# Edge attributes straight into the matmul operand, their weighting on ScalarE, and a new order of VectorE's steps in a graph convolution

### What is the reference?

```python
def reference(x, src, dst, edge_attr_32, edge_weight, W, b):
    h = jnp.maximum(_layernorm(x, axis=-1), 0.0)
    msg_x = edge_weight[:, None] * h[dst]
    agg = jax.ops.segment_sum(msg_x, src, num_segments=6250)
    msg_e = edge_weight[:, None] * edge_attr_32
    agg_e = jax.ops.segment_sum(msg_e, src, num_segments=6250)
    return x + jnp.concatenate([agg, agg_e], axis=1) @ W + b
```

### What does the change do?

- `ea_s` is gone. The edge attributes of a group are loaded into the columns 64 to 95 of each of the 6 chunks of `X_s`, which has five slots in place of two. A chunk of `X_s` is 97 columns wide, so the 32 attributes of an edge lie alone.
- `make_X` loses its product with the weights and its wait for the matmuls of two groups before (that wait stands in `make_S` now). ScalarE's `scale` covers 96 columns in place of 64.
- VectorE's order within a step is another: the three `make_LW` come early, `add_O` of the second window sum goes to the start of the next step, the first behind `make_S`.
- The ends of the parts are found on 64 rows in place of 128, the groups are spread over the steps by a table (here one a step, as before), and the loops of later passes, which these inputs do not take, are written out. The waits of TensorE, ScalarE and GpSimd keep their order.

```diff
-    HALF_NG = NG // 2
+    HALF_NG = -(-NG // 2)
+    NG2 = 2 * HALF_NG
+    PARTS = 2 * TURNS
+    GROUP_STEPS = TURNS * STEPS + 2
...
-        dst_r = sb("dst_r", [P, PE_EDGES // 4], I32)
+        dst_r = sb("dst_r", [PARTS, PE_EDGES // 2], I32)
...
-        ea_s = sb("ea_s", [P, STEPS, CH, D], F32)
-        X_s = sb("X_s", [P, 2, CH, KS], F32)
+        X_s = sb("X_s", [P, STEPS, CH, KS], F32)
...
-        def scatters(n, s):
...
+        group_of_step = {g * GROUP_STEPS // NG: g for g in range(NG)}
+
+        def group_at(n, s):
+
+            return group_of_step.get(n * STEPS + s)
...
-                sp.dma_start(ea_s[:, s], edge_attr[bass.ds(e0, GROUP), :].rearrange("(p k) d -> p k d", p=P)).then_inc(edges_in[s], 16)
+                sp.dma_start(X_s[:, s, :, WIN_S:ONE], edge_attr[bass.ds(e0, GROUP), :].rearrange("(p k) d -> p k d", p=P)).then_inc(edges_in[s], 16)
...
-            def scale(g, es, xs):
+            def scale(g):
+                xs = g % STEPS
                 act.wait_ge(X_set, g + 1)
                 for k in range(CH):
-                    last = act.activation(X_s[:, xs, k, 0:WIN_S], X_s[:, xs, k, 0:WIN_S], ACT.Copy, scale=w_s[:, es, k:k + 1])
+                    last = act.activation(X_s[:, xs, k, 0:ONE], X_s[:, xs, k, 0:ONE], ACT.Copy, scale=w_s[:, g % STEPS, k:k + 1])
                 last.then_inc(XW_set, 1)
...
-            def make_X(g, n, es, xs):
-                dve.wait_ge(edges_in[es], (n + 1) * 80)
+            def make_X(g):
+                es, xs = g % STEPS, g % 2
+                dve.wait_ge(edges_in[es], (g // STEPS + 1) * 80)
+                dve.tensor_tensor(q_s[:, xs, :], dst_g[:, es, :], base[:, bass.ds(g + TURNS, 1)].to_broadcast([P, CH]), ALU.subtract).then_inc(q_set, 1)
+                dve.wait_ge(q_set, g + 1)
+                dve.tensor_tensor(X_s[:, es, :, 0:WIN_S], ramp[:, 0:WIN_S].unsqueeze(1).to_broadcast([P, CH, WIN_S]),
+                                  q_s[:, xs, :].unsqueeze(2).to_broadcast([P, CH, WIN_S]), ALU.is_equal).then_inc(X_set, 1)
+
+            def make_S(g):
+                es, xs = g % STEPS, g % 2
                 after(dve, Ms_ready, g * 2 - 2)
-                dve.tensor_tensor(q_s[:, xs, :], dst_g[:, es, :], base[:, bass.ds(g + TURNS, 1)].to_broadcast([P, CH]), ALU.subtract).then_inc(q_set, 1)
-                dve.tensor_tensor(X_s[:, xs, :, WIN_S:ONE], ea_s[:, es], w_s[:, es, :].unsqueeze(2).to_broadcast([P, CH, D]), ALU.mult)
-                dve.wait_ge(q_set, g + 1)
-                dve.tensor_tensor(X_s[:, xs, :, 0:WIN_S], ramp[:, 0:WIN_S].unsqueeze(1).to_broadcast([P, CH, WIN_S]),
-                                  q_s[:, xs, :].unsqueeze(2).to_broadcast([P, CH, WIN_S]), ALU.is_equal).then_inc(X_set, 1)
-
-            def make_S(g, es, xs):
                 dve.tensor_tensor(S_s[:, xs], src_bc[:, es, :].rearrange("p (k j) -> p k j", k=CH),
                                   src_s[:, es, :].unsqueeze(2).to_broadcast([P, CH, P]), ALU.is_equal).then_inc(S_set, 1)
...
-                    j, t, k = PER * s, n * STEPS + s, RC * s
-                    if s and scatters(n, s - 1):
-                        make_index(n, s - 1)
-                    elif s == 0 and two:
-                        make_index(n - 1, STEPS - 1)
+                    j, k, before_g, after_g = PER * s, RC * s, group_at(n, s - 1), group_at(n, s + 1)
+                    if s and two:
+                        add_O(n, j - 2)
+                    elif before:
+                        add_O(n - 1, NB - 2)
+                    if before_g is not None:
+                        make_index(before_g)
                     if routes:
                         make_OH(n, par, k + 1)
                     if two:
@@ -860,42 +850,42 @@
                         add_O(n, j - 1)
                     elif before:
                         add_O(n - 1, NB - 1)
+                    if two:
+                        make_LW(n, par, j + 1)
                     if routes:
                         make_OH(n, par, k + 2)
+                    if after_g is not None:
+                        make_X(after_g)
+                    if two:
+                        make_LW(n, par, j + 2)
+                    if routes:
+                        make_OH(n, par, k + 3)
                     if prep and s == 0:
-                        places(n + 1, 1 - par, half + par + 1)
+                        places(n + 1, 1 - par)
                         make_H(n + 1)
                     if prep and s == 1:
                         pieces_rest(n + 1, 1 - par)
                     if prep and s == 3:
                         pieces_3(n + 1, 1 - par)
+                    if after_g is not None:
+                        make_S(after_g)
                     if two:
-                        make_LW(n, par, j + 1)
-                    if scatters(n, s + 1):
-                        make_X(t + 1, n + (s == STEPS - 1), (s + 1) % STEPS, (par + s + 1) % 2)
-                    if routes:
-                        make_OH(n, par, k + 3)
+                        add_O(n, j)
                     if prep and s in (1, 2, 3):
                         pick(n + 1, s - 1)
-                    if two:
-                        add_O(n, j)
-                        make_LW(n, par, j + 2)
-                    if scatters(n, s + 1):
-                        make_S(t + 1, (s + 1) % STEPS, (par + s + 1) % 2)
                     if prep and s == STEPS - 1:
                         make_pos(n + 1, 1 - par)
-                    if two:
-                        add_O(n, j + 1)
                     if routes and s < STEPS - 1:
                         make_OH(n, par, k + RC)
                     elif prep:
                         make_OH(n + 1, 1 - par, 0)
-                    if fixed and n == TURNS and in_main[0] and s == 0:
+                    if n == TURNS and in_main[0] and s == 0:
                         top_rank()
-                    if fixed and n == TURNS and in_main[0] and s == 2:
+                    if n == TURNS and in_main[0] and s == 2:
                         count_passes()
 
             def drain():
+                add_O(TURNS, NB - 2)
                 add_O(TURNS, NB - 1)
 
...
-                    last = pe.matmul(Ms_ps[0:KS, c * P:(c + 1) * P], X_s[:, (par + s) % 2, k0 + c, :], S_s[:, (par + s) % 2, k0 + c, :], start=True, stop=True)
+                    last = pe.matmul(Ms_ps[0:KS, c * P:(c + 1) * P], X_s[:, g % STEPS, k0 + c, :], S_s[:, g % 2, k0 + c, :], start=True, stop=True)
```

More of the change, by code:

```diff
@@ L296, in gnn_kernel, with one_pass @@
                   *((s, NB * (TURNS + 1)) for s in (LW_set, Mr_ready, Mr_set, O_ready, O_added))]
-        def scatters(n, s):
-            return not isinstance(n, int) or n * STEPS + s < NG
+        group_of_step = {g * GROUP_STEPS // NG: g for g in range(NG)}
+        def group_at(n, s):
+            return group_of_step.get(n * STEPS + s)
         def after(eng, s, value):
-            if not isinstance(value, int) or value > 0:
+            if value > 0:
                 eng.wait_ge(s, value)
-        def one_pass(eng, head, turn, drain, written_out):
+        def one_pass(eng, head, turn, drain):
             head()
[L309 to L320, removed]
+            for n in range(TURNS + 1):
+                turn(n, n % 2)
             drain()
@@ L374, in clear_table, with load_group @@
                 sp.dma_start(flat, zeros[:].unsqueeze(1).to_broadcast([P, 8, ZCOL])).then_inc(table_set[r], 16)
-            def load_group(s, group):
-                last = isinstance(group, int) and group == NG - 1
+            def load_group(group):
+                s = group % STEPS
+                last = group == NG - 1
                 e0 = E - GROUP if last else group * GROUP + E0
@@ L419, in _, with turn @@
             sp.wait_ge(by_chunk_out, 16)
[L421 to L424, removed]
+            def turn(n, par):
                 for s in range(STEPS):
-                    if s == 0 and not (fixed and n > TURNS - 3):
+                    if s == 0 and n < TURNS - 2:
                         sp.wait_ge(pay_set, n + 1)
-                        sp.sem_inc(slot_taken, 1)
                         load_redges(par, n + 2)
-                    if s == 1:
-                        if not (fixed and n < 2):
+                    if s == 1 and n < TURNS:
+                        if n >= 2:
                             sp.wait_ge(O_ready, n * NB)
-                            sp.sem_inc(slot_taken, 1)
                         load_rwindow(par, n)
[L435 to L439, removed]
+                    g = group_at(n, s)
+                    if g is not None and g + STEPS < NG:
+                        sp.wait_ge(index_set, g + 1)
+                        load_group(g + STEPS)
+                        load_window(g + STEPS)
             def one(main):
@@ L533, in keep_slots @@
                 act.wait_ge(R_ready, n * PE_CH + RC * (gi + 1))
-                if gi == 0 and not (isinstance(n, int) and n < 2):
```

(96 more changed lines are left out.)

123 lines of the change are left out of this document (59 added, 64 removed).

### Where does the old version spend its time?

One profiled execution on the slowest core, in us unless ns is written; L12 is line 12 of the kernel. 1 busy time (PEld: TensorE's weight loads), 2 busy tenths in 40 slices (PEclk: granted clock), 3 DMA queues, 4 the chain that ended last, 5 costly groups with the idle time before them and its releaser, 6 DMA issues.

```text
span 2084.0 us, 44336 instructions
## 1 busy us (share of the span) xinstructions
PE 1737.4 (83%) x14437; PEld 1543.3 (74%) x14437; DVE 1766.5 (85%) x4539; ACT 1089.2 (52%) x2581; POOL 1655.2 (79%) x997
## 2 busy tenths in 40 slices
PE   2588888888888888888889888888888888888871
PEld 1477777777777777777778777777787777777761
DVE  5588898888988988888888888988988889888755
ACT  2365555555555555555555555555555555555520
POOL 4188888888888888888888888888888888888881
PEclk8799999999999999999999999999999999999975
DMA  8655555555555555555555555555555555555437
GB/s 230 212 100 86 82 89 80 83 92 84 92 83 82 91 78 89 87 82 87 87 82 77 91 83 83 91 86 82 91 78 85 91 84 93 83 76 83 57 36 255
DMA packets 302227, 196.94 MB, mean 95 GB/s; under 512 B 111012, under 2 KB 268981, under 8 KB 301480
## 3 DMA queue, kind: packets, MB, share of 16 engines
q0 software_dynamic: 139968, 63.11, 32.5%
q1 hardware_dynamic: 160396, 126.30, 22.3%
q10 hardware_dynamic: 1626, 4.59, 0.7%
HBM read 114.20 MB, written 80.31 MB: 93 GB/s over the span
## 4 chain that ended last, share of the span: by engine, by line
PE 53%; DVE 19%; DMA 9%; issue 9%; POOL 5%; SPq 1%; ACT 1%; POOLq 0%; DVEq 0%; ACTq 0%
PE Mr_ps L1062 15%; PE Or_ps L1072 13%; DVE area_x L832 8%; DMA table<-area_g,index 8%; PE R_ps L1039 8%; PE Ys_ps L1014 7%; PE Ms_ps L1004 6%; POOL table L658 5%; PE TC_ps L1053 3%; DVE OH L818 2%; DVE xb_sb L840 2%; DVE area_x L823 2%; DVE rank L804 1%; DVE area_g L760 1%; DMA area_g<-table 1%
## 5 line engine op out<-in xcount | busy, mean ns | idle before, releaser
L658 POOL DMA_INDIRECT table<-area_g,index x972 | 1634.2, 1681 | 373.3 <-issue 225.0
L1062 PE MATMUL Mr_ps<-area_x 125*128 125x128 f32 x3136 | 472.4, 290 | 207.4 <-DVE area_x L832 202.8
L1062 PEld LDWEIGHTS Mr_ps<-area_x 125*128 125x128 f32 x3136 | 391.9, 193 | 304.7 <-DVE area_x L832 291.5
L840 DVE TENSOR_TENSOR xb_sb<-xb_sb,Or_ps 128x384 f32<-128x384 f32 (+1 forms) x480 | 281.8, 587 | 230.5 <-PE Or_ps L1072 226.7
L1072 PE MATMUL Or_ps<-G_r,area_x 128*128 128x128 f32 x3136 | 446.4, 281 | 16.7 <-DVE xb_sb L840 16.7
L832 DVE SCALAR_TENSOR_TENSOR area_x<-ramp,area_x 125x128 f32<-125x128 f32 x1568 | 451.9, 346 | 0.0
L1039 PE MATMUL R_ps<-OH,pay 128*101 128x512 bf16 (+1 forms) x1920 | 439.4, 337 | 3.2 <-DVE OH L818 2.4
L550 ACT COPY area_x<-Mr_ps 128x384 f32<-128x384 f32 (+1 forms) x480 | 244.6, 510 | 340.0 <-PE Mr_ps L1062 330.0
L1072 PEld LDWEIGHTS Or_ps<-G_r,area_x 128*128 128x128 f32 x3136 | 393.5, 194 | 19.2 <-issue 19.2
L818 DVE TENSOR_SCALAR OH<-wide,pos,valid 128x1226 bf16<-128x1226 f16 x640 | 390.2, 610 | 0.1
L521 ACT COPY area_g<-Ys_ps 128x387 f32<-128x387 f32 x324 | 156.5, 483 | 384.6 <-DMA table<-area_g,index 271.0
(11 more groups left out here) (114 smaller groups left out, 1009.3 us busy)
## 6 DMA issues: line engine op xcount, KB each, us to landing
src_bc<-src_by_chunk_rows SPq DMA_DIRECT2D x162, 384.0 KB
ea_s<-in_edge_attr_dram SPq DMA_DIRECT2D x162, 96.0 KB
table<-area_g,index POOLq DMA_INDIRECT x972, 3.5
ea_r<-in_edge_attr_dram SPq DMA_DIRECT2D x32, 320.0 KB
table<-zeros SPq DMA_DIRECT2D x3, 3136.0 KB, 15.7
G_s<-g_rows SPq DMA_DIRECT2D x162, 32.0 KB, 3.5
area_h<-table SPq DMA_DIRECT2D x7, 448.0 KB, 9.5
area_x<-table SPq DMA_DIRECT2D x7, 448.0 KB, 10.9
```

The costliest lines, as they stand in the source:

```text
L658: pool.indirect_dma_start(tables[r], bass.IndirectOffsetOnAxis(index[:, s, k:k + 1], 0), rows[:, s, k, 0:F], None, bounds_check=bound, oob ...
L840: dve.tensor_tensor(xb_sb[:, h0:h0 + k, :], xb_sb[:, h0:h0 + k, :], Or_ps[:, 0:k * P].rearrange("p (k c) -> p k c", c=P), ALU.add).then_in ...
L1062: last = pe.matmul(Mr_ps[:, i * P:(i + 1) * P], XT[0:SLOTS, (par + s) % 2, h0 + i - HIS[s], 0:P], LW[0:SLOTS, (par + 1 + j) % 2, i, :], st ...
```

### How long did it take before?

| | before |
|---|---|
| median of 3 runs | 2080.41 us (2080.15 to 2085.38) |
| profiled execution, and its span | 2085.82 us, 2084.0 us |
| TensorE busy (matmuls) | 1737.4 us (83%) |
| VectorE busy | 1766.5 us (85%) |
| ScalarE busy | 1089.2 us (52%) |
| GpSimd busy | 1655.2 us (79%) |
| DMA share in the stretch 200 to 1800 us | 0.55 to 0.56 |
| first scatter begins, last scatter ends | 98.15 us, 2037.03 + 1.55 us |
| one of the last 20 scatters, when few loads are left | 1.55 us, as a rule |
| granted TensorE clock, mean | 0.97 |
| DMA packets in all | 302,227 |

### What was predicted before the run?

GpSimd's scatter stream was taken to bound the long middle (1926 us). About 0 to -10 us from less VectorE work and 10 to 25 us added by small packets led to 2092 us, without an explicit sum; range 2055 to 2140.

### Faster or slower?

Run time went up by 2.4%.

The changed kernel takes 2131.8 us (2131.32 to 2132.78, 4 runs) against 2082.41 us for the kernel before, measured beside it: a ratio of 1.0237, with a 95% interval of 1.0219 to 1.0255, or 49 us more. The profiled execution has a span of 2130.1 us against 2084.0.

A forecast was written before the change was run, and what follows sets the result against it.

The forecast's parts named there:

- GpSimd sets the pace, not VectorE: Long middle of the kernel: 972 indirect scatters of 1681 ns, about 0.30 us apart, 1926 us, fill the time with hardly a hole.
- None of VectorE's work lies on GpSimd's chain, 0 to -10 us: VectorE's 57.2 us less, its moved additions and ScalarE's wider scaling were to change GpSimd's chain by about 0 to -10 us.
- ScalarE's wider scaling: ScalarE scales 96 columns in place of 64, 972 times; 52% busy, it has room, and none lies on GpSimd's chain.
- 104,000 small packets add 14 points of DMA share: Edge-attribute loads in 128 B pieces: about 104,000 more packets at 46 ns each, some 14 points more DMA share.
- price of 10 to 25 us: Small packets slow the scatters sharing the DMA engines: a tenth to a fifth of 127 us added, 10 to 25 us.
- the 127 us: What the 972 scatters already take beyond the 1.55 us of undisturbed late ones, 0.131 us each.
- The 2060 us of the other side: Not slower, if small packets slip between the scatters' and a less busy VectorE shortens long scatters: 2060 us; faster, chance 0.28.

### Why was the prediction right in direction and wrong in size?

The forecast was 2092 us, slower by some 10 us; it measured 2131.8 us, slower by 49.

**"GpSimd sets the pace, not VectorE": right for the changed kernel, and only half of it for the kernel before.** The 972 indirect scatters, by which GpSimd adds the message rows into the tables, run back to back, 0.30 us apart, from 98 us to 2039 us before and from 99 us to 2090 us in the changed kernel. That stream is 50 us longer: 37 us in the scatters (1681 to 1720 ns) and 13 us in the gaps. But before the change TensorE's work ended at 2043.5 us, 5 us after the last scatter, and the chain that ended last ran to 72% over TensorE and VectorE; the two streams were about equally long. In the changed kernel TensorE ended at 2082.4 us, 8 us ahead of the last scatter, and 83% of the chain are the scatters with their landings and gaps. TensorE's wait for VectorE's operand did go (202.8 us before, 6.6 left), and ScalarE's wait for scatters rose from 271.0 to 391.9 us.

**"None of VectorE's work lies on GpSimd's chain, 0 to -10 us": this is the step that failed.** It took VectorE to act on GpSimd only by handing over indices. With the new order of VectorE's steps alone, with the load and the weighting put back, the kernel was 29 us slower than before (2114.57 us, ratio 1.0138). Taking the attribute product off VectorE in that order, with packed loads and with ScalarE's wider scaling in its place, made it 15 us slower still (ratio 1.0211), with 57 us less work on VectorE. The main cause of the outcome is this: a scatter that starts while VectorE is already in an operation with two inputs in SBUF, or in the bf16 one-hot, stands still until that operation ends, and then takes its remaining 1.42 us. In the changed kernel 482 of the 552 scatters of over 1.6 us end 1.40 to 1.44 us after the end of the operation that they began in. The new order put other operations on their starts. In the kernel before, 47 scatters began in the long window comparison and lasted 1.91 us on average; in the changed one it was 115, at 2.10 us. For the comparison of sources it went from 20 to 74 scatters, and the 285 scatters in the short instructions of `make_LW` (0.35 us each, two inputs in SBUF) lasted 1.58 us where 298 now last 1.67 us. These three added about 100 us. The bf16 one-hot went the other way, from 259 to 117 scatters, 43 us less, and the product that is gone took 17 us with it. What all scatters lasted beyond 1.55 us rose from 129 to 166 us, which is the 37 us above. The 13 us in the gaps are not explained by this.

The control for it: with the window comparison replaced by a maximum of one input, equally long and in the same place, 114 scatters began inside it and lasted 1.55 us. Scatters that met an idle VectorE lasted 1.55 us too, 169 before and 129 in the changed kernel. The Trainium skill, SBUF — State Buffer, section "Who interferes with whom", states that a VectorE instruction with two SBUF inputs contends with a GpSimd instruction that reads SBUF, that a two-port mode of VectorE does too, that `tensor_reduce` never does, and that whoever comes second fully blocks. The traces agree on two inputs (2.10 us), on `tensor_reduce` (1.55 us) and on who comes second (1.83 us for the 580 scatters that start when such an operation has begun, 1.55 us for the 47 that start just before one); the one-hot blocks as well (1.74 to 1.80 us), but which mode it ran in no trace shows. The same section infers that `tensor_tensor` does not delay GpSimd's descriptor generation; here the scatters inside one last 0.5 us longer, and the measurement decides.

What the control also shows is that the sum can't be moved one operation at a time: the replacement gave 12 us in the new order (2120.68 us, ratio 1.0179 with an interval of 1.0133 to 1.0225), as the scatters met other operations in its place, and nothing in the old (2082.53 us, ratio 0.9986), where few scatters had met it and TensorE's chain was as long. Why the two streams settle into one rhythm and not another was not tested. That ScalarE waits for scatters to free rows, which ties each step of VectorE to six scatters, is a likely reason and only argued.

**"104,000 small packets add 14 points of DMA share": wrong by far, while its price of 10 to 25 us was near in one order.** The attributes land in pieces of 128 B, and the forecast priced each at the queue's mean of 46 ns, a mean over long and short packets. In the kernel before with nothing altered but that, the hardware queue went from 22.3% to 24.5%. That is (0.245 × 2092.8 - 0.223 × 2084.0) × 16 over 103,680 packets, some 7 ns for each one more. That kernel took 2101.92 us, 18 us more (ratio 1.0088), at scatters of 1685 ns. In the new order, the same packets cost about 5 us (1.0237 against 1.0211), within what the measurements tell apart. The forecast had them lengthen the scatters. The traces show them in the gaps, if anywhere: without the wait at the start these hold 306 to 314 us in the four kernels with packed loads and 313 to 324 us in the four with small packets, and what part of the 18 us that makes stays open. So the price was near by luck, as a share of a lengthening that did not come; and a tenth of the 127 us that it was a share of is 13 us, not 10. The 2060 us of the other side came from no sum.

**ScalarE's wider scaling: right that it has room.** 366 ns for 96 columns against 338 for 64, 26 us more over the kernel at 51% busy. It was not run alone; it is part of the 15 us above. That it costs nothing is argued from the trace of the changed kernel, where no scatter waits for an index.

The direction was right by luck: it came from the packets, and the loss is mostly VectorE's order. The range of 2055 to 2140 us held the time only because it was wide. By the runs the 49 us are 29 for the order, 15 for the product taken off VectorE in that order and 5 for the packets; this splits the measured loss and checks nothing.

### What carries over to other kernels?

Where GpSimd's indirect DMAs set the pace, look at what VectorE is in when each of them starts. Here an operation with two inputs in SBUF, or the bf16 one-hot, added the rest of its own length to the scatter; one that reduces added nothing, and one that reads PSUM 0.03 to 0.07 us on average. Then an order of VectorE's steps that frees TensorE can lose more on GpSimd than it gains, and so, it seems, can taking work off VectorE. Compare the mean of the scatters with that of undisturbed ones (1681 against 1550 ns here): it is a cost that no row of waits shows.

### What I had not expected of the hardware

- Back-to-back operations of VectorE can block a scatter as one: 0.60, 0.84 and 0.95 us in a row made it last 3.24 us. Between the window comparison and the `make_LW` behind it a scatter gets in: it ended 1.41 us after the comparison (at 1494.35 us for 1492.94), though `make_LW` has two SBUF inputs as well.
- The blocking seems to go both ways: the one-hot of 0.60 us took 0.84 us at 1490.90 us, half a microsecond into a scatter, and its mean rose from 610 to 624 ns; no run tested it.
- A packet of 128 B more on the hardware queue took about 7 ns of one DMA engine, where the mean of all packets of that queue is 46 ns.
- The granted clock of TensorE was 1.00 (2.4 GHz) between 100 and 2000 us in the kernel before and 0.95 on average in the changed one: in 50 short stretches, 177 us together, it was 1.2 GHz. Just before 49 of them TensorE had stood still for 1.8 to 3.8 us, as from 726.1 to 728.2 us, where the clock fell at 728.3 us. Over the whole execution it was 0.93 to 0.94 in every kernel with the new order and 0.97 in every one with the old. TensorE's waits at one line rose: 105.7 us for ScalarE's copy of the summed messages, up to 3.8 us at a time, where it was 12.9 us and at most 1.4 us.
